# Transposed 16-bit edge counts, made inside the edge stage and read by both neighbour sums

## The diff under test

In `counts`, ACT makes a 16-bit copy of each window behind the clearing of its bank, and SP stores the copies of a group to a second DRAM table, `halves`.

In `edge_softmax`, each of the first 100 chunks also carries a quarter of one 128-row block of `halves`: six or seven blocks of 128 x 128. SP loads them, PE turns them with a 16-bit identity into a bank of their own (`turn_counts`, L1870 of the changed kernel), ACT copies them out (`counts_to`, L2046), SP stores them in the table `turned`. Two quarters overlap by one block, which is written twice. PSUM for this comes from `es_rp`, which shrinks from two banks to one. Therefore `turn_out` now fills one bank in two halves, `linear_b` stands between the halves on PE, and ACT empties each half with one copy of 512 columns instead of two of 256.

In `sum_neighbours`, the program for counts up to 256 loads blocks of `turned` (800 KB) from ACT's queue straight into the 16-bit tile, and turns and copies nothing.

PE's list in one step of the edge loop, before: `es_rp` is turn_out, `en_pb` linear_b, `en_pa` linear_a, `en_pv` variance.

```diff
+        half = sb("cbuf_half", [P, 2, GW, PART], BF16)
...
                             nc.scalar.copy(acc[:, bank, 0:PART + 1], none[:, :]).then_inc(cleared, 1)
+                            if i == 0:
+                                act.wait_ge(half_stored[s], 16 * h)
+                                act.sem_inc(passed, 1)
+                            nc.scalar.copy(half[:, s, i, :], cbuf[:, s, i, 0:PART]).then_inc(halved[s], 1)
...
+                        sp.wait_ge(halved[s], GW * h + GW)
+                        sp.sem_inc(passed, 1)
+                        sp.dma_start(d["halves_part"][bass.ds((2 * h + s) * GW * P, GW * P), :]
+                                     .rearrange("(w p) n -> p w n", p=P),
+                                     half[:, s, :, :]).then_inc(half_stored[s], 16)
...
+QT0, QT1 = 6, 7
+assert 2 * (QT0 + QT1) == NBK + 1 and NCH >= 4 * NBK
+
+
+def quarter(h, s):
+
+    block = (h >> 1).with_bounds(min_val=0, max_val=NBK - 1) if not isinstance(h, int) else h >> 1
+    first = (h & 1).with_bounds(min_val=0, max_val=1) if not isinstance(h, int) else h & 1
+    n = (QT0, QT1)[s]
+    return bass.ds(block * P, P), bass.ds(first * (2 * QT0 * P) + s * QT0 * P, n * P), n
...
-        rp = ps("es_rp", [P, 2, BANK])
+        rp = ps("es_rp", [P, BANK])
+        cp = ctx.enter_context(nc.psum_tensor("es_cp", [P, 2 * BANK], BF16))
+        cin = sb("es_cin", [P, 2, QT1 * P], BF16)
+        cout = sb("es_cout", [P, 2, QT1 * P], BF16)
+        id16 = sb("es_id16", [P, P], BF16)
...
+                def load_counts(h, s):
+                    c = 2 * h + s
+                    rows_, cols_, n = quarter(h, s)
+                    sp.dma_start(cin[:, s, 0:n * P], d["halves"][rows_, cols_]).then_inc(c_loaded[s], 16)
+
+                def store_counts(h, s):
+                    c = 2 * h + s
+                    rows_, cols_, n = quarter(h, s)
+                    sp.wait_ge(c_copied, c + 1)
+                    sp.sem_inc(passed, 1)
+                    if s == 0:
+                        sp.wait_ge(c_stored[1], 16 * h)
+                        sp.sem_inc(passed, 1)
+                    sp.dma_start(d["turned"][rows_, cols_], cout[:, s, 0:n * P]).then_inc(c_stored[s], 16)
...
                         store_rows(h + s - 1, 1 - s)
+                        store_counts(h + s - 1, 1 - s)
...
+                    if left >= 3:
+                        sp.wait_ge(c_turned, c + 1)
+                        sp.sem_inc(passed, 1)
+                        load_counts(h + 1, s)
...
-                def turn_out(h, s):
+                def turn_counts(h, s):
+                    c = 2 * h + s
+                    pe.wait_ge(c_loaded[s], 16 * h + 16)
+                    pe.wait_ge(c_copied, c)
+                    for t in range((QT0, QT1)[s]):
+                        last = nc.tensor.transpose(cp[:, t * P:(t + 1) * P], cin[:, s, t * P:(t + 1) * P], id16[:, :])
+                    last.then_inc(c_turned, 1)
+
+                def turn_out(h, s, between):
                     c = 2 * h + s
                     pe.wait_ge(s0_ready, c + 1)
                     pe.wait_ge(s1_ready, c + 1)
                     for t in range(CT):
-                        pe.wait_ge(rows_out, CT * c + t + 1)
+                        if t == CT // 2:
+                            between()
+                        if t % 2 == 0:
+                            pe.wait_ge(rows_out, 2 * c + t // 2 + 1)
+                        to = rp[:, (t % 2) * 2 * P:(t % 2 + 1) * 2 * P].rearrange("p (h q f) -> p q h f", h=2, q=2)
                         for i, x in enumerate((s0, s1)):
-                            last = nc.tensor.transpose(rp[:, t % 2, i * P:(i + 1) * P],
-                                                       x[:, s, t * P:(t + 1) * P], k["ident"][:, :])
-                        last.then_inc(rows_turned, 1)
+                            last = nc.tensor.transpose(to[:, i, :, :], x[:, s, t * P:(t + 1) * P], k["ident"][:, :])
+                        if t % 2:
+                            last.then_inc(rows_turned, 1)
...
-                    if not (isinstance(c, int) and c == 0):
-                        turn_out(h + s - 1, 1 - s)
-                    if left >= 2:
-                        linear_b(c + 2, s, c + 1)
+
+                    def next_b():
+                        if left >= 2:
+                            linear_b(c + 2, s, c + 1)
+                    if isinstance(c, int) and c == 0:
+                        next_b()
+                    else:
+                        turn_out(h + s - 1, 1 - s, next_b)
                     if left >= 3:
                         linear_a(h + 1 + s, 1 - s)
+                    if left >= 1:
+                        turn_counts(h, s)
                     if left >= 2:
                         variance(c + 2)
...
-                    for t in range(CT):
-                        act.wait_ge(rows_turned, CT * c + t + 1 + CT)
-                        nc.scalar.copy(rows[:, s, t, :, :].rearrange("p h (q f) -> p h q f", f=F),
-                                       rp[:, t % 2, 0:2 * P].rearrange("p (q h f) -> p h q f", q=2, h=2))\
+                    for j in range(2):
+                        act.wait_ge(rows_turned, 2 * c + j + 1 + 2)
+                        nc.scalar.copy(rows[:, s, 2 * j:2 * j + 2, :, :].rearrange("p t h w -> p (t h w)"), rp[:, :])\
                           .then_inc(rows_out, 1)
+
+                def counts_to(h, s):
+                    c = 2 * h + s
+                    n = (QT0, QT1)[s]
+                    act.wait_ge(c_turned, c + 1)
+                    act.wait_ge(c_stored[s], 16 * h)
+                    act.sem_inc(waited, 1)
+                    nc.scalar.copy(cout[:, s, 0:n * P], cp[:, 0:n * P]).then_inc(c_copied, 1)
...
+                        counts_to(h, s)
                         root(c + 1)
                     if left >= 2:
                         square(c + 2, s)
...
+                        act.wait_ge((summed if small else turned)[s], (1 if small else NS) * h)
+                        act.sem_inc(opened, 1)
+                        act.dma_start((ct16 if small else cnt)[:, s, :],
+                                      d["turned" if small else "counts"][rows, :]).then_inc(loaded[s], 16)
...
+                    if small:
+                        over_fives(act, load)
+                        return
...
+                        if small:
+                            pe.wait_ge(loaded[s], 16 * h + 16)
...
+                        over_fives(pe, add)
```

More of the change, by code:

```diff
@@ L1320, in counts @@
                              "win_passed"))
-        drained, stored = ([sem(f"{x}{s}") for s in range(2)] for x in ("banks_drained", "counts_stored"))
+        drained, stored, halved, half_stored = (
+            [sem(f"{x}{s}") for s in range(2)]
+            for x in ("banks_drained", "counts_stored", "counts_halved", "halves_stored"))
         with nc.Block() as block:
@@ L1690, in edge_softmax @@
         w3p = ps("es_w3p", [P, BANK])
-        rp = ps("es_rp", [P, 2, BANK])
+        rp = ps("es_rp", [P, BANK])
[3 more added lines that the diff above has]
+        id16 = sb("es_id16", [P, P], BF16)
+        c_loaded, c_stored = ([sem(f"es_{x}{s}") for s in range(2)] for x in ("c_loaded", "c_stored"))
+        id_made, c_turned, c_copied, waited = (sem(f"es_{x}") for x in ("id_made", "c_turned", "c_copied", "waited"))
         idx_ready, stored, pen_loaded, turned3, tops_stored = (
@@ L1786, in _ @@
                     load_penalty(0, s)
+                for s in range(2):
+                    load_counts(0, s)
                 for s in range(2):
@@ L1795, in _ @@
                 sp.wait_ge(stored[1], 32 * (NCH // 2))
+                for s in range(2):
+                    sp.wait_ge(c_stored[s], 16 * (NCH // 2))
             @block.tensor
@@ L1855, in _ @@
                 variance(1)
+                pe.wait_ge(id_made, 1)
                 steps(pe, step)
-                turn_out(NCH // 2, 0)
+                turn_out(NCH // 2, 0, lambda: None)
             @block.vector
@@ L1861, in _ @@
                 nc.vector.memset(mx[:, 1, BANK:BANK + 1], -BIG).then_inc(zeroed, 1)
-                nc.vector.memset(s0[:, 1, BANK - 1:BANK], 0.0).then_inc(rows_turned, CT)
-                nc.vector.memset(s1[:, 1, BANK - 1:BANK], 0.0).then_inc(rows_out, 2)
+                nc.vector.memset(s0[:, 1, BANK - 1:BANK], 0.0).then_inc(rows_turned, 2)
+                nc.vector.memset(s1[:, 1, BANK - 1:BANK], 0.0).then_inc(rows_out, 1)
                 dve.wait_ge(zeroed, 1)
-                dve.wait_ge(rows_turned, CT)
-                dve.wait_ge(rows_out, 2)
+                dve.wait_ge(rows_turned, 2)
+                dve.wait_ge(rows_out, 1)
                 def indices(h, s):
@@ L1881, in _ @@
                 indices(0, 1)
+                nc.vector.tensor_copy(id16[:, :], k["ident"][:, :]).then_inc(id_made, 1)
                 norm(0, 0)
@@ L2171, in sum_neighbours @@
         rest = agg
```

(39 more changed lines are left out.)

6 lines of the change are left out of this document (4 added, 2 removed).

## What the kernel has to compute

```python
# third layer: softmax over the edges of a destination, with a small network d(edge)
logits = w1[target] - w2[source] + d
e = exp(logits - seg_max[target]); a = e / denom[target]
out = segment_sum(a * (w3[source] + d), target)
# fourth layer, twice: a mean over neighbours, then dense products
agg = segment_sum(x[src], dst); cnt = segment_sum(1, dst)
out = (agg / max(cnt, 1)) @ W_l + x @ W_r + b
```

## Baseline

| | us |
|---|---|
| median of three runs | 3383.93 |
| profiled execution, device time | 3396.81 |
| its span, first to last instruction | 3394.8 |
| `counts`, first to last window (L1361 to L1392) | 141.8 to 639.0 |
| `edge_softmax`, logits of the first chunk to those of the last (L1891) | 1779.7 to 2925.7 |
| n1, first turn to last addition | 3035.2 to 3164.9 |
| n2, first turn to last addition | 3239.4 to 3369.2 |

### One profiled run, no edit

How to read it: one execution, slowest core, us unless ns; L and a number is a source line. 1 busy time by engine, 2 the same in 40 slices (tenths; PEclk the granted TensorE clock), 3 DMA queues, 4 the chain that set the end, 5 groups by cost and what they waited for, 6 DMA issues and landing times. The chain is left out here.

```text
span 3394.8 us, 40395 instructions
## 1 busy us (share of the span) xinstructions
PE 2168.0 (64%) x7467; PEld 1082.8 (32%) x7468; DVE 2350.9 (69%) x4531; ACT 1857.5 (55%) x2599; POOL 1070.9 (32%) x984
## 2 busy tenths in 40 slices
PE   3477777347776466737846666666666666329586
PEld 1122222133222222212233333333333333129576
DVE  3888888658999868669927677777777777561223
ACT  0133334327777444338827777777777777416254
POOL 1000000000101000004217777777777777500000
PEclk8666666555555589859957676776677676659788
DMA  2122222114555489615514444444444444338084
GB/s 76 40 77 87 82 82 84 61 39 155 193 205 213 162 339 374 252 59 212 212 34 128 121 129 128 124 134 123 125 130 123 134 123 131 83 149 335 10 344 150
DMA packets 233423, 489.02 MB, mean 144 GB/s; under 512 B 35166, under 2 KB 182446, under 8 KB 210918
## 3 DMA queue, kind: packets, MB, share of 16 engines
q1 hardware_dynamic: 206694, 433.86, 35.9%
q0 software_dynamic: 26688, 54.65, 6.5%
HBM read 322.72 MB, written 168.13 MB: 145 GB/s over the span
## 5 line engine op out<-in xcount | busy, mean ns | idle before, releaser
L1737 POOL DMA_INDIRECT es_got<-w,es_idx x808 | 899.1, 1113 | 335.6 <-issue 319.5
L1361 PE MATMUL acc<-src_hot,dst_hot 128*128 128x401 f16 x1008 | 353.0, 474 | 139.7 <-DVE src_hot L1338 98.6
L1836 PE MATMUL en_pv<-en_sq,avg 128*128 128x512 f32 x202 | 189.8, 1039 | 286.9 <-ACT en_sq L1935 283.8
L802 PE MATMUL pd_dn<-hT,pd_lhs 66*128 66x512 f32 (+1 forms) x350 | 282.8, 989 | 104.6 <-DVE pd_m L858 94.5
L1338 DVE TENSOR_SCALAR src_hot<-iota,col_key 128x400 f16<-128x400 f16 x1008 | 322.6, 320 | 0.0
L1336 DVE TENSOR_SCALAR dst_hot<-iota_blk,row_key 128x128 f16<-128x128 f16 x1008 | 254.3, 252 | 75.1 <-PE acc L1361 74.6
L1390 ACT COPY cbuf<-acc 128x401 f32<-128x401 f32 x200 | 98.7, 493 | 306.5 <-PE acc L1361 277.3
L1891 DVE TENSOR_TENSOR es_lg<-es_dn,es_w2p 128x512 f32<-128x512 f32 x101 | 69.5, 688 | 276.2 <-PE es_w2p L1804 276.2
L1963 ACT COPY es_rows<-es_rp 128x256 f32<-128x256 f32 x404 | 144.3, 373 | 151.5 <-PE es_rp L1818 133.3
L1361 PEld LDWEIGHTS acc<-src_hot,dst_hot 128*128 128x128 f16 x1008 | 102.4, 102 | 390.4 <-issue 386.2
L2198 ACT CAST n_ct<-n_tp 128x512 bf16<-128x512 f32 (+1 forms) x350 | 161.1, 572 | 117.7 <-PE n_tp L2216 117.7
(11 more groups left out here) (492 smaller groups left out, 4914.6 us busy)
## 6 DMA issues: line engine op xcount, KB each, us to landing
n_cnt<-counts_part SPq DMA_DIRECT2D x50, 1600.0 KB, 8.8
rows<-es_rows SPq DMA_DIRECT2D x202, 256.0 KB, 2.7
counts_part<-cbuf SPq DMA_DIRECT2D x50, 800.0 KB, 3.6
pd_cnt<-counts_part SPq DMA_DIRECT2D x25, 1600.0 KB, 9.5
near<-pd_out SPq DMA_DIRECT2D x25, 1600.0 KB, 6.2
ns_near<-near SPq DMA_DIRECT2D x25, 1600.0 KB, 10.0
ns_cnt<-counts_part SPq DMA_DIRECT2D x25, 1600.0 KB, 6.8
ss_cnt<-counts_part SPq DMA_DIRECT2D x25, 1600.0 KB, 6.6
```

The costliest lines, as they stand in the source:

```text
L802: nc.tensor.matmul(dn[:, i, 0:w], lhs[:, s, :], k["hT"][0:W66, 0, a:a + w], start=True, stop=True).then_inc(prods, 1)
L1361: last = nc.tensor.matmul(acc[:, bass.ds(banks[i], 1), 0:PART + 1], dst_hot[:, s, i, :], src_hot[:, s, i, 0:PART + 1], start=False, stop=F ...
L1737: pool.indirect_dma_start(got[:, s, t, half * 2 * F:(half + 1) * 2 * F], None, d["w23"], bass.IndirectOffsetOnAxis(ap=idx[:, s, half, t:t ...
L1836: nc.tensor.matmul(pv[:, :], avg[:, :], sq[:, :], start=True, stop=True).then_inc(var, 1)
```

## Expected

PE bounds the neighbour sums; POOL's gather issuing bounds the edge loop, an ACT and PE chain close behind. -148.9 + 30 + 2 = -117 us, from 3383.9 to 3267 us; own range 3248 to 3300, wide range 3236 to 3335.

## Timing with the edit

Run time went down by 4.2%.

The changed kernel takes 3240.24 us (median of 4, 3238.59 to 3242.50), the kernel before 3381.93 (median of 4). The ratio is 0.9579, with a 95% interval of 0.9563 to 0.9596: 141.7 us less, where 117 were forecast. The profiled execution took 3238.59 us, with a span of 3236.7.

A forecast was written before the change was run, and what follows sets the result against it.

The forecast's parts named there:

- part 1: Neighbour sums n1 and n2: turning and copying leave, each takes 55.3 us, together -148.9 us.
- rival A: Edge loop: the copy is hidden, the chain stays at or under POOL's period, cost 0; 3237 us, chance 0.20.
- Part 2: Edge loop: the counts' copy on ACT lengthens the chain past POOL's gathers, +0.30 us a chunk, +30 us for 100.
- part 3: Counts stage: the 16-bit copies cost 0 in the loop and +2 us at the end.
- Rival D: Neighbour sums: bound by their loads, +24 us for both, 3291 us, chance 0.05.
- Two limits of 11.44 and 11.67 us: Edge loop, per chunk: POOL's eight gathers, and the chain through ACT and PE with the copy; +0.30 us taken.
- The 10.85: Edge loop before the change: earliest next logits by the chain through ACT and PE, in us after a chunk's logits.
- the rule weighed in the prediction: PE's clock: transposes do not count as activity, so the counts' turns could not help variance; no size in the sum.
- Rivals B and C: Edge loop: several waits add up, 3303 to 3361 us, chance 0.15; PE never leaves 1.2 GHz, 3547 us, chance 0.05.

## Looking back

### Why the prediction was right, point by point

The direction and most of the size come from part 1. The 3240 lies under the forecast's own 3248 to 3300 and inside the wide range only because rival A had set its lower end; by the forecast's own argument that is luck. Part 2 was 33 us too dear, part 3 five too cheap.

- *Part 1, the sums (-148.9)* held: -150.6. It allowed 5.5 us at the low clock; the granted clock rose 3.3 us after the first product in n1 and 4.5 in n2, and the sums took 1.1 and 0.5 us less than the 55.3 forecast. Rival D falls: PE waited for no load.
- *Part 2, the copy in the edge loop (+30)* is the term that was mis-sized: it measured -3.5 in the profiled pair, and in the five kernels whose edge loop is the changed one the logits took 1130 to 1142 us, where two with the loop of before took 1139 and 1146. Its first half was nearly right: the chain becomes longer, by 0.77 us (11.33 against 10.56, with seven gathers), where I had 0.82. The step that failed is "Two limits of 11.44 and 11.67 us, each with some scatter, give a mean a little above the larger one". The 10.85 from which 11.67 was built is 0.29 us more than the 10.56 measured: it laid variance and turn_in end to end, while by the trace PE begins turn_in 0.2 us before variance is through (2223.14 against 2221.65 + 1.70 in the chunk above), and the logits then start 1.27 us behind turn_in, not 1.36. It also took variance at 2.07 us in every chunk. That is its median, but also its longest: the pairs took 1.12 to 2.08 us, not the 1.2 to 2.4 that I had read from single products, which overlap. With the shorter ones the chain's mean is 11.20. And 11.44 was no limit of POOL's but its time at the phase that the gathers then had to the scans. The row for that was in the earlier trace rows: 940 ns at the least, 1952 at the most, a spread that I averaged away.
- *Rival A's* time (3237) is what came, for another reason than the first it gave: variance did not run faster, its matmul's median is 1061 ns after as before. So of the rule weighed in the prediction nothing shows in the edge loop. Its other reason, more slack on ACT, did not hold either: root moved by 0.7 to 0.8 us, nearly the whole copy (0.78 and 0.89 us, less 0.09 of overlap). What held is the rival's first sentence, that the chain stays at or under POOL's period, because the chain was shorter than I had it.
- *Part 3, counts (+2)* was +7. The casts are free, as said, and the tail cost 1. The 6 us in the loop come with SP's second store, a term that part 3 left out; I had weighed SP's new transfers for the edge stage alone.
- *Rivals B and C* needed late exponentials or a late turn of the counts. The second exponential stood at T + 4.84, and ACT did not wait for the counts' turn, which was done by T + 4.4 in the chunk above, earlier than the 5.0 to 5.5 forecast. One reading of that part was wrong without effect: PE still stands 0.54 us for ACT between the halves of turn_out there.

### What to carry to other kernels

When a mean duration carries a limit, look at its least and greatest first: a spread of two to one can mean that the instruction waits for something inside itself (here a gather for a scan), and its sum is then no capacity. Where two chains share a loop, cut one of them down (here a gather of eight) and read the other alone before adding anything to either. A loop that loses its short turns to waits can take extra work for nothing (3381.9 against 3382.9 us with the useless copy), and taking work off it can make it slower (3278.6 against 3240.2).

### What the runs showed that I had not expected

- A gather that POOL issues while VectorE runs a scan of 512 columns stalls until the scan ends, from 0.94 us up to 1.94, and the profile books the stall as busy time of the gather, not as a wait.
- The loop adapts: with a copy more (12.16 us a chunk) the gathers lengthened to 1183 ns on average, with the same gaps of 0.30 us. POOL looks as saturated as before, yet PE waited for gathers for only 5.6 us between 1791 and 2900. So a POOL that looks saturated need not be the limit.

```profile
L1768 POOL DMA_INDIRECT es_got<-w,es_idx x789 | 933.3, 1183 | 344.1 <-issue 341.7 <-DVE es_idx L1945 2.4
```

- A store of 0.4 MB every 10 us on SP's queue cost 6 us of 490, and none on POOL's.
